# Start order of a four-layer attention and expert kernel: loads, set-up, masks and weight splits of the first two slots rearranged

### What does this kernel compute?

```python
for l in range(4):
    x = x + tanh(g_xattn[l]) * xattn[l](layernorm(x), ctx_1024, ctx_1024, mask[l])
    x = x + tanh(g_ffn[l]) * moe[l](layernorm(x))
# xattn: softmax(q k^T / sqrt(8) [+ mask | window | decay]) v, 16 heads, then @ Wo + bo
# moe, layers 0 and 1: top 2 of 8 experts, 128 -> 512 -> 128; layer 2: top 2 gated-linear
# experts and a shared one, 128 -> 128 -> 128; layer 3: the first choice alone
```

### Which lines change?

Seven things are moved; no arithmetic of the result is changed.

1. SP loads the small biases first, then lane 0, then the attention weights of layer 0 alone (those of layers 1 to 3 later, one by one), then masks, lane 1, the rest of the small tensors and the first expert weights.
2. ACT runs one Exp on a small tile ahead of its first copy; the tanh of the gates goes from ahead of slot 0 to its step 4.
3. DVE clears and places the spreading matrices of k first, those of q after v is taken; clearing v_cols goes to POOL; POOL computes the first norm's 1/std ahead of scaling wq.
4. For phases 0 and 1, k is spread into bank hbank in place of smax, without waiting for q's low part.
5. The first block of splitting expert weights starts at step 6 of slot 0 in place of step 2.
6. Masks are made at listed steps of slots 0 to 4, in place of steps 0 to 2 of slot 0 and step 2 of slots 1 to 4.
7. In slots 0 and 1, PE gets the scores of steps 2, 4 and 6 at the head of the step before.

```diff
+        mask_steps = {(0, 0): 1, (1, 2): 2, (1, 7): 3, (2, 2): 4, (2, 7): 5, (3, 2): 6, (4, 2): 7}
...
-        for i, (slot, s) in enumerate(((0, 2), (LANES + LAG - 1, 2), (2 * LANES + LAG, 1))):
+        for i, (slot, s) in enumerate(((0, 6), (LANES + LAG - 1, 2), (2 * LANES + LAG, 1))):
...
+        def k_bank(n):
+            return hbank if filling(n) else smax
...
-                load_lane(0)
-                for w, name in ((wk, "wk"), (wv, "wv"), (wq, "wq")):
-                    sp.dma_start(w[:, :, :], ins[name].rearrange("l p n -> p l n")).then_inc(w_attn, 16)
+                def load_attn(l):
+                    for w, name in ((wk, "wk"), (wv, "wv"), (wq, "wq")):
+                        sp.dma_start(w[:, l, :], ins[name][l]).then_inc(w_attn, 16)
                 for dst, src in first:
                     sp.dma_start(dst, src).then_inc(w_first, 16)
+                load_lane(0)
+                load_attn(0)
                 for i in range(2):
                     load_mask(i)
-                sp.dma_start(wo[:, :, :], ins["wo"].rearrange("l p n -> p l n")).then_inc(w_out, 16)
+                load_lane(1)
                 sp.wait_ge(zeroed, 2)
                 for dst, src in small:
                     sp.dma_start(dst, src).then_inc(w_small, 16)
-                for b in range(1, LANES):
-                    load_lane(b)
-                for i in range(2, 2 * LANES):
+                for i in range(2, 4):
                     load_mask(i)
                 for j in range(UP_RING):
                     load_up(j)
+                sp.dma_start(wo[:, :, :], ins["wo"].rearrange("l p n -> p l n")).then_inc(w_out, 16)
+                for b in range(2, LANES):
+                    load_lane(b)
+                for l in range(1, LAYERS):
+                    load_attn(l)
+                for i in range(4, 6):
+                    load_mask(i)
                 load_down(0)
                 for j in range(UP_RING, EXPERTS):
                     load_up(j)
+                for i in range(6, 2 * LANES):
+                    load_mask(i)
                 load_down(1)
...
-                pool.wait_ge(ident_made, 2)
-                pool.tensor_copy(ident_r[:, :], ident[:, :]).then_inc(ident_made, 1)
+                pool.memset(v_cols[:, :, :, :, :], 0.0).then_inc(v_zeroed, 1)
+                pool.wait_ge(const_made, 1)
+                rstd(an, 0)
                 pool.wait_ge(w_attn, 48)
                 pool.tensor_scalar(wq[:, 0, :], wq[:, 0, :], DK ** -0.5, None, ALU.mult).then_inc(q_scaled, 1)
...
-                pool.wait_ge(const_made, 1)
-                rstd(an, 0)
+                pool.wait_ge(v_zeroed, 1)
+                pool.memset(v_cols[:, :, :, :, 0], 1.0).then_inc(v_zeroed, 1)
                 make_masks(0)
+                pool.wait_ge(ident_made, 2)
+                pool.tensor_copy(ident_r[:, :], ident[:, :]).then_inc(ident_made, 1)
...
-                        if slot == 0 and s < LANES - 1:
-                            make_masks(s + 1)
+                        if (slot, s) in mask_steps:
+                            make_masks(mask_steps[slot, s])
...
                 def spread_k(n):
-                    pe.wait_ge(q_lo, n + 1)
-                    pe.wait_ge(v_ready, n + 1)
-                    spread(n, "k", smax, k_lo, k_spread)
+                    if filling(n):
+                        if n:
+                            pe.wait_ge(max_red, STEPS * n)
+                    else:
+                        pe.wait_ge(q_lo, n + 1)
+                        pe.wait_ge(v_ready, n + 1)
+                    spread(n, "k", k_bank(n), k_lo, k_spread)
...
                         if a is not None and f is None:
-                            if s % 2 == 0 and s < STEPS:
-                                max_scores(a, s)
+                            if s == 0:
+                                max_scores(a, 0)
+                            if s % 2 and s + 1 < STEPS:
+                                max_scores(a, s + 1)
                             if s % 2 == 0 and 2 <= s <= STEPS:
                                 turn_max(a, s // 2 - 1)
                             if s % 2 == 0 and s < STEPS:
...
+                act.wait_ge(const_made, 1)
+                act.activation(exp_sum[:, :], minus_half[:, :], ACT.Exp).then_inc(table_read, 1)
                 act.wait_ge(w_first, FIRST)
                 high_part(0, "k", k_proj, k_hi, smax[:, 1, 0:S])
...
-                for t in (spread_two["q"], spread_two["k"], spread_one["q"], spread_one["k"]):
+                for t in (spread_two["k"], spread_one["k"], spread_two["q"], spread_one["q"]):
                     dve.memset(t[:, :, :].bitcast(F32), 0.0).then_inc(v_set, 1)
...
                 statistics(an, 0, 0)
-                dve.memset(v_cols[:, :, :, :, :], 0.0).then_inc(v_set, 1)
...
+                place_spread("k", (0, 2), (1,))
...
                 normalise(an, 0)
                 dve.wait_ge(w_first, FIRST)
+                low_part(0, "k", k_hi, k_lo, smax[:, 1, 0:S])
+                dve.wait_ge(v_zeroed, 2)
+                take_v(0)
+                place_spread("q", (0, 1), (2,))
...
                 dve.wait_ge(q_scaled, 2)
-                dve.wait_ge(spread_made, 6 * GROUPS + 1)
-                low_part(0, "k", k_hi, k_lo, smax[:, 1, 0:S])
-                take_v(0)
                 low_part(0, "q", q_hi, q_lo, smax[:, 0, S:2 * S])
                 copy_k_stack(0)
```

More of the change, by code:

```diff
@@ L205, in flamingo_layers @@
             sem("iota_made"), sem("dist_made"), sem("decay_made"), sem("tanh_made"), sem("v_set"))
+        v_zeroed, table_read = sem("v_zeroed"), sem("table_read")
         rows_made, cols_made = sem("rows_made"), sem("cols_made")
@@ L502, in _ @@
                     for s in range(SLOT_STEPS):
-                        if slot == 0 and s < LANES - 1:
-                            make_masks(s + 1)
-                        if slot == 0 and s == 5:
-                            pool.wait_ge(w_small, SMALL)
+                        if (slot, s) in mask_steps:
+                            make_masks(mask_steps[slot, s])
+                        if slot == 0 and s == 1:
+                            pool.wait_ge(w_attn, 48 * LAYERS)
                             pool.tensor_scalar(wq[:, 1:LAYERS, :], wq[:, 1:LAYERS, :], DK ** -0.5, None, ALU.mult)\
                                 .then_inc(q_scaled, 1)
+                            pool.wait_ge(w_small, SMALL)
                             pool.tensor_scalar(col_bias["bq3"][:, :], col_bias["bq3"][:, :], DK ** -0.5, None, ALU.mult)\
                                 .then_inc(q_scaled, 1)
+                        if slot == 0 and s == 6:
                             pool.wait_ge(tanh_made, 1)
@@ L515, in _ @@
                             pool.wait_ge(bo_scaled, 3)
-                        if slot in range(1, LANES + 1) and s == 2:
-                            make_masks(LANES + slot - 1)
                         if a is not None and s == 6:
@@ L535, in kv_project @@
                     layer, b = n // LANES, n % LANES
-                    pe.wait_ge(w_attn, 48)
+                    pe.wait_ge(w_attn, 48 if n < LANES else 48 * LAYERS)
                     pe.wait_ge(ctx_loaded[b], 16)
@@ L559, in spread @@
                 def spread(n, which, bank, parts_done, done):
-                    pe.wait_ge(spread_made, 6 * GROUPS + 1)
+                    pe.wait_ge(spread_made, (3 if which == "k" else 6) * GROUPS + 1)
                     pe.wait_ge(parts_done, n + 1)
@@ L569, in spread_k @@
                 def spread_k(n):
-                    pe.wait_ge(q_lo, n + 1)
-                    pe.wait_ge(v_ready, n + 1)
-                    spread(n, "k", smax, k_lo, k_spread)
+                    if filling(n):
[5 more added lines that the diff above has]
+                    spread(n, "k", k_bank(n), k_lo, k_spread)
                 def spread_q(n):
-                    pe.wait_ge(k_ready, n + 1)
+                    if filling(n):
+                        pe.wait_ge(v_ready, n + 1)
+                    else:
+                        pe.wait_ge(k_ready, n + 1)
                     spread(n, "q", smax, q_lo, q_spread)
@@ L639, in times_v @@
                         pe.wait_ge(v_ready, n + 1)
-                        pe.wait_ge(v_set, 7)
+                        pe.wait_ge(v_zeroed, 2)
                         if n:
@@ L932, in _ @@
                 copy_q_stack(0)
-                act.wait_ge(w_small, SMALL)
-                act.activation(tanh_g[:, :], gates[:, :], ACT.Tanh).then_inc(tanh_made, 1)
                 for slot in range(PHASES + LAG):
@@ L945, in _ @@
                             copy_sums(prev, 1)
+                        if slot == 0 and s == 4:
+                            act.wait_ge(w_small, SMALL)
+                            act.activation(tanh_g[:, :], gates[:, :], ACT.Tanh).then_inc(tanh_made, 1)
                         if a is not None and s == 3 + HH // 2:
@@ L1030, in copy_k_stack @@
```

(30 more changed lines are left out.)

### Where does the old version spend its time?

One profiled execution on the slowest core, in us unless ns is written; L12 is line 12 of the kernel. 1 busy time (PEld: TensorE's weight loads), 2 busy tenths in 40 slices (PEclk: granted clock), 3 DMA queues, 4 the chain that ended last, 5 costly groups with the idle time before them and its releaser, 6 DMA issues.

```text
span 835.2 us, 17893 instructions
## 1 busy us (share of the span) xinstructions
PE 763.1 (91%) x6320; PEld 617.9 (74%) x6320; DVE 524.4 (63%) x2340; ACT 397.6 (48%) x738; POOL 101.0 (12%) x164
## 2 busy tenths in 40 slices
PE   3677999999999999999999989889898899999997
PEld 2343687887888787787888866666676688887987
DVE  5657666656676765655556567887787866655232
ACT  1252535444444667677666733424242354544543
POOL 4758101011000000000010100000010101000000
PEclk9986999999999999999999995999798999999999
DMA  6636000100000240000000001100000000000000
GB/s 170 202 108 179 27 1 1 52 1 2 2 1 27 64 115 1 2 1 2 1 2 1 2 2 39 38 1 2 1 1 1 1 2 1 8 2 8 1 8 7
DMA packets 22151, 22.72 MB, mean 27 GB/s; under 512 B 3104, under 2 KB 15920, under 8 KB 22064
## 3 DMA queue, kind: packets, MB, share of 16 engines
q1 hardware_dynamic: 22064, 21.57, 9.2%
HBM read 21.04 MB, written 0.52 MB: 26 GB/s over the span
## 4 chain that ended last, share of the span: by engine, by line
PE 80%; DVE 10%; issue 4%; DMA 2%; ACT 2%; SPq 2%; POOL 1%; ACTq 0%; DVEq 0%
PE ybank L531 25%; PE hbank L531 22%; PE smax L531 12%; PE sexp L531 12%; PE cbank L531 8%; DVE smax L1061 2%; DVE qm_stack L1081 2%; PE cbank L659 1%; DMA up_in<-in_up_w 1%; DVE acc L1214 1%; SPq L363 1%; DVE q_lo L1002 1%; DMA pre_act<-in_mask 1%; POOL mask L405 1%; DVE row_max L1061 1%
## 5 line engine op out<-in xcount | busy, mean ns | idle before, releaser
L877 ACT ACTIVATE probs<-sexp 128x1024 f32<-128x1024 f32 x96 | 98.3, 1024 | 135.7 <-PE sexp L531 135.5
L915 ACT ACTIVATE hidden<-hbank,hid_bias 128x256 f32<-128x256 f32 x256 | 100.3, 475 | 77.1 <-PE hbank L531 76.9
L531 PE MATMUL ybank<-down_a,hidden 128*128 128x128 f32 x1024 | 129.4, 279 | 1.6 <-DVE acc L1214 1.6
L531 PEld LDWEIGHTS ybank<-down_a,hidden 128*128 128x128 f32 x1024 | 119.2, 192 | 8.1 <-issue 2.3
L1061 DVE CUSTOM_DVE_ANT_0 smax<-smax,mask 128x256 f32<-128x256 f32 x224 | 88.3, 456 | 57.3 <-PE smax L531 49.9
L531 PE MATMUL hbank<-normed_hi,up_hi 128*128 128x256 f32 x384 | 116.5, 303 | 1.4 <-ACT hidden L915 1.3
L531 PE MATMUL hbank<-normed_lo,up_hi 128*128 128x256 f32 x384 | 107.9, 281 | 0.0
L531 PE MATMUL hbank<-normed_hi,up_lo 128*128 128x256 f32 x384 | 107.8, 281 | 0.0
L1214 DVE SCALAR_TENSOR_TENSOR acc<-ybank,gate_use,acc 128x128 f32<-128x128 f32 x224 | 68.0, 345 | 50.6 <-PE ybank L531 50.2
L531 PE MATMUL smax<-k_stack,q_stack 32*128 32x256 f32 x480 | 63.7, 340 | 21.0 <-DVE qm_stack L1081 17.7
L531 PEld LDWEIGHTS hbank<-normed_hi,up_hi 128*128 128x128 f32 x384 | 72.6, 189 | 9.7 <-issue 7.0
(11 more groups left out here) (198 smaller groups left out, 1266.4 us busy)
## 6 DMA issues: line engine op xcount, KB each, us to landing
up_in<-in_up_w SPq DMA_DIRECT2D x24, 256.0 KB, 2.6
pre_act<-in_mask SPq DMA_DIRECT2D x16, 256.0 KB, 2.8
glu_w<-in_glu_w SPq DMA_DIRECT2D x3, 512.0 KB, 5.1
x<-in_x SPq DMA_DIRECT2D x4, 128.0 KB, 2.6
ctx_t<-in_ctx_t SPq DMA_DIRECT2D x4, 128.0 KB, 2.6
out<-x SPq DMA_DIRECT2D x4, 128.0 KB, 1.8
wk<-in_wk SPq DMA_DIRECT2D x1, 256.0 KB, 3.0
wv<-in_wv SPq DMA_DIRECT2D x1, 256.0 KB, 3.4
```

The source lines that it names most:

```text
L531: return nc.tensor.matmul(o, lhs, rhs, **kw)
L877: last = act.activation(probs[:, k % PROBS, :, :, :].rearrange("p j t n -> p (j t n)"), sexp[:, :, :].rearrange("p j n -> p (j n)"), ACT.Exp)
L915: last = act.activation(hidden[:, done % 2, 2 * u + c, :], hbank[:, u, c * S:(c + 1) * S], func, bias=hid_bias[layer][:, e, 2 * u + c:2 * ...
```

### How fast was the old version?

| | before |
|---|---|
| time, median of 3 | 836.03 us |
| profiled execution, its time / its span | 837.02 us / 835.2 us |
| PE busy | 763.1 us (91%) |
| DVE busy | 524.4 us (63%) |
| ACT busy | 397.6 us (48%) |
| POOL busy | 101.0 us (12%) |
| chain that ended last, share by engine | PE 80%, DVE 10%, issue 4%, DMA 2%, ACT 2%, SPq 2%, POOL 1% |

### What was predicted before the run?

The prediction took PE to bound the kernel from about 90 us on and a chain of waits before that, where savings reach the end in full: 7 + 8 + 6 - 1 = 20 us, so 816 us, range 806 to 827.

### Did it help?

The edit saved 1.1% of the run time.

The kernel after took 825.85 us (median of 4 runs, 823.14 to 828.38), the kernel before 834.65 us in the same session (832.99 to 836.88); the ratio is 0.9892, 95% interval 0.9844 to 0.9941. It is faster by about 9 us, where 20 were forecast; the time lies in the stated range of 806 to 827 us, near its slow end.

A forecast was written before the change was run, and what follows sets the result against it.

The forecast's parts named there:

- Set-up: Stretch before the first scores: early table read, k in its own bank, smaller first loads, 1/std ahead; 7 us saved.
- The estimate of 14.5 to 16 us for the first scores: End of the set-up: the first scores were to start then, where they started at 22.06 us before.
- The stand on the weight load: Slot 0: the chain's 7.92 us on a load of up_in goes if splitting starts at step 6; 8 us saved.
- The pace of slots 0 and 1: Earlier even scores spare DVE waiting, 0.7 to 1 us from each of seven pairs of steps; 6 us saved.
- the risk: Slots 0 and 1: at the half clock PE's own work would set the pace and the 6 us term be nothing.
- Costs of the later splits and masks: Split loads and later masks may cost 1 us, taken off the sum of savings.
- The feared way to end slower: Slot 2: weights not split in time, PE stands on six loads at up to 7.92 us, some 40 us; kernel 856 us.

### Why was the prediction too high?

**What made the kernel faster.** Slot 0 stood at the end of two paths: the first scores (22.06 us before) and the load path, SP's issues, masks through POOL, then the ring of expert weight tiles, whose third tile was split only at 41.71 us. The change takes both out of the way: scores start at 16.18 us, and no weights are split before step 6. That is the main cause, and most of the gain needs both halves: with the set-up changed alone slot 0 ended 0.52 us earlier than before, with the splitting moved alone 1.88 us, with both (and the masks moved, the scores in their old place) 7.72 us. In the whole time neither half alone is faster: 835.25 us, ratio 0.9991 (0.9956 to 1.0026), with the set-up alone, and 843.75 us, ratio 1.0079 (1.0051 to 1.0107), with the splitting alone, which lost in slot 1 for a mask load what slot 0 had won. The splitting with the masks moved along, but with the old set-up, was not run, so what it gives without the set-up is open. Together, and without the early scores, slot 1 ends at 81.65 us in place of 88.93; with them at 79.86. Of the 9.07 us of lead there, 9.05 are left at the end of slot 9.

**Set-up, forecast 7 us, measured 5.9.** The estimate of 14.5 to 16 us for the first scores was missed by 0.18 us, at 16.18. The mechanism was right: k is spread 4.39 us earlier, without waiting for q's low part. What was missed is that this term is no term by itself: in the kernel before, scores that started 5.55 us earlier ended slot 0 only 0.52 us earlier, since the third weight tile still came at 41.9 us.

**The stand on the weight load, forecast 8 us, measured 2 to 3.** This is the step that failed most. The prediction took the 7.92 us that a load of expert weights holds in the chain of waits for time that would be saved. PE had queued work during the load and idled 0.90 us in it and 3.27 us at its end. Moving the splitting alone shortened slot 0 by 2.93 us; beside the other parts it gave 2.18 (27.34 us from first scores to the slot's end in place of 29.52). The chain says what ended last, not how much sooner the next thing could have ended.

**The pace of slots 0 and 1, forecast 6 us, measured 1.45.** The prediction expected that issuing the scores of steps 2, 4 and 6 one step early would take 0.7 to 1 us from each of seven pairs of steps. It named the risk, that at the half clock PE's own work would set the pace, but put its hope in the clock staying up without the long idle stretch. It did not: the kernel after ran at 0.50 from 17.9 to 41.7 us and from 55.4 to 79.3 us, and two steps of slot 1 took 6.8 to 7.3 us. With 212 useless matmuls in PE's gaps the clock stayed at its upper level through slot 1, and two steps took 5.4 to 5.8 us, so it was the clock that held the pace. Even so, the early scores were worth little at either level: 1.31 us in slot 0, 0.14 in slot 1, and 0.46 in both with the clock held up for part of the time. One pair alone gave what was forecast for each: the first of slot 0, 5.90 us in place of 6.84, and 4.24 in place of 5.43 with the clock held up. The other pairs changed by 0.23 us or less in the kernel after, and the first of slot 1 by nothing (5.81 us) at the upper clock; what else bounds a pair was not taken apart.

**Costs of the later splits and masks, forecast 1 us, measured 0.4 at most** (slot 1 without early scores 37.79 us, before 37.35). Even this is no cost of theirs by the marks: the last pair of steps took 6.76 us in place of 5.98, with the clock at its upper level from 81.8 to 85.3 us before and at the lower one up to 80.8 us there, and the rest of the slot was 0.34 us shorter. The feared way to end slower, a ring too late for slot 2 at some 40 us (six stands of 7.92 us would be 47.5), did not come: from 74 to 123 us PE stood 1.9 us in all. With the splitting moved and the mask list left as it was the kernel did end slower, in another form, a stand of 13.8 us on POOL for a mask load queued behind the weights, and 7.35 us of idle PE.

The terms as measured, to the end of slot 1: 5.54 (set-up) + 2.18 (stand) - 0.44 (slot 1) + 1.79 (early scores, 0.34 of them a difference in the first scores) = 9.07 us. The 0.34 us are not made by the early scores: in the kernel after the clock rose during the spreading of q, and in the one with the scores put back it did not (the last section has the rows).

**Left open.** From the end of slot 9 to that of slot 15, where the kernels share their code, the profiled executions took from 275.0 us (the kernel after with the scores of steps 2, 4 and 6 put back in their own step) to 282.1 us (the kernel after), with a granted clock of 0.96 and 0.66 from 540 to 560 us; why was not sought. One kernel differs so between its own executions too: with the scores put back they took 822.34 to 828.0 us, at mean clocks of 0.971 and 0.948. For this reason the whole times of the variants between 821 and 826 us don't rank them.

### What carries over to other kernels?

Before adding up what two changes save, ask of each stage which paths end in it: a gain on one is only waiting time until the other is shortened too, and hold a wait in the chain against the idle time of the engine that sets the pace: here 7.92 us in the chain stood against 3.27 us of idle PE, and were worth 2.2 to 2.9. When loads are drawn later, follow everything that is queued behind them, here masks, to the engine that wants them. And where PE sets the pace after gaps, look at its granted clock first: here reordering PE's work bought 1.45 us while it ran at half rate.

### What did the runs show of the hardware?

**Up to its first recorded change the granted clock reads 1.00 in these profiles, also where PE runs at the half rate.** In the kernel before, the windows give 1.00 up to 44 us. Its PE timeline, k's spreading for phase 0 and for phase 1, the same matmuls:

```profile
15.70 0.42 PE L531 MATMUL smax<-k_lo,spread_k_low 128*128 128x256 f32 x1
...
15.92 0.41 PE L531 MATMUL smax<-k_hi,spread_k_high 128*128 128x256 f32 x1
16.13 0.41 PE L531 MATMUL smax<-k_lo,spread_k_low 128*128 128x256 f32 x1
...
56.57 0.28 PE L531 MATMUL smax<-k_hi,spread_k_high 128*128 128x256 f32 x1
56.69 0.28 PE L531 MATMUL smax<-k_lo,spread_k_low 128*128 128x256 f32 x1
```

They start 0.21 us apart at 16 us and 0.12 us apart at 57 us, where the clock was up again after a recorded 0.50. The groups of four score matmuls in slot 0 tell the same:

```profile
34.13 0.80 PE L531 MATMUL hbank<-k_stack,q_stack 32*128 32x256 f32 x4
...
41.38 0.50 PE L531 MATMUL hbank<-k_stack,q_stack 32*128 32x256 f32 x4
```

So PE ran at the half rate in slot 0 of the kernel before, too, up to about 40.7 us, although the clock reads 1.00 there. It was up only from there to the recorded fall at 44.3 us. The Trainium skill, "TensorE: Matmul & The Clock Gate", section "What's actually happening", says in its words that "the default state is throttled, and activity releases the throttle"; by that page a kernel starts at the half rate, and the spacing of these matmuls agrees.

**The clock fell after thin stretches of PE's work and rose after dense ones, and the same work is thin at one level and dense at the other.** In the kernel after, the clock fell at 55.4 us, after PE had been busy for 1.65 of the 3.4 us from 52, and rose at 79.3 us, after PE had been busy without a break from 66.75 us on. In the kernel with 124 matmuls added it fell at 62.5 us, after PE had been busy for 1.26 of the 3 us before. At the half rate such work fills PE (9.44 of 10 us from 60 us on in the kernel after); at the full rate it leaves gaps, and the clock falls again. With 212 added matmuls it read 1.00 from 28.9 us on through slot 1.

**The same work does not always raise the clock at the same point.** The end of q's spreading, first in the kernel after, then in the one with the scores put back, which have the same set-up:

```profile
14.57 0.28 PE L550 MATMUL smax<-q_hi,spread_q_high 128*128 128x256 f32 x1
14.69 0.28 PE L550 MATMUL smax<-q_lo,spread_q_low 128*128 128x256 f32 x1
...
14.69 0.41 PE L550 MATMUL smax<-q_hi,spread_q_high 128*128 128x256 f32 x1
14.90 0.41 PE L550 MATMUL smax<-q_lo,spread_q_low 128*128 128x256 f32 x1
```

PE was busy for 3.94 and 3.88 of the 4 us before 14.3 us. In the first kernel the matmuls are then 0.12 us apart, in the second they stay 0.21 us apart, and the first scores come at 16.18 and 16.52 us.
